# Writing and loading the first head group's rows ahead of the others in an on-chip attention stage

### Which function is being tuned?

```python
x = x + _L1_attn_ref(_layernorm(x, axis=-1), Wq, bq, Wk, bk, Wv, bv, Wo, bo)
# _L1_attn_ref:
q = jnp.einsum('bsd,ed->bse', x, Wq) + bq      # k, v alike
q = q.reshape(b, s, NUM_HEADS, D_K).transpose(0, 2, 1, 3)   # k, v alike
scores = jnp.einsum('bhqd,bhkd->bhqk', q, k) / math.sqrt(D_K)
attn = jax.nn.softmax(scores, axis=-1)
out = jnp.einsum('bhqk,bhkd->bhqd', attn, v)
out = out.transpose(0, 2, 1, 3).reshape(b, s, D_MODEL)
return jnp.einsum('bsd,ed->bse', out, Wo) + bo
```

### What does the change do?

1. SyncE writes the rows of the first four heads (partitions 0 to 31) first: query block 0, the keys, the mids. The mids of the other twelve heads and the first heads' remaining query blocks follow only after all that the first scan needs, the mids apart, has been loaded. The keys and queries of the other heads come last.
2. GpSimd's queue puts the shift of unit 0 ahead of the loads of group 1, the shifts of units 1 and 2 ahead of parts of them, and the 16 bias additions behind the shift of unit 2.
3. The projections use four banks (4, 5, 0, 1) in turn in place of two (4, 5).
4. ScalarE waits for four writes (the other heads' mids and the first heads' queries) before its first absolute value, since that value overwrites the mids.

```diff
+        def proj_bank(n):
+            return bank((4, 5, 0, 1)[n % 4])
+
...
             for n, (side, c) in enumerate(BLOCKS):
-                if n >= 2:
-                    pe.wait_ge(s["low_part"], n - 1)
+                if n >= 4:
+                    pe.wait_ge(s["low_part"], n - 3)
...
-                nc.tensor.matmul(bank(4 + n % 2), WQKV1[:, side * D:(side + 1) * D],
+                nc.tensor.matmul(proj_bank(n), WQKV1[:, side * D:(side + 1) * D],
                                  XT[:, c * BANK:(c + 1) * BANK], start=True, stop=True).then_inc(s["proj_raw"], 1)
...
                 nth = nth_abs(u, at)
+                if nth == 0:
+                    act.wait_ge(s["q_out"], 16 * 4)
                 act.wait_ge(s["abs_raw"], nth + 1)
...
-            pool.wait_ge(s["q_out"], 16 * 2)
+            pool.wait_ge(s["q_out"], 16 * 4)
             for u in range(1, NC):
                 load_queries(u, s["chunks_in"])
-            load_keys(1, s["group_in1"])
-            pool.wait_ge(s["mid_in"], 16 * (K_LOADS + 2))
-            load_mids(1)
-            for u in range(NC, 2 * NC):
-                load_queries(u, s["group_in1"])
-            wait_normed(pool, s, T)
-            for t in range(T):
-                x_tile = X[:, t * P:(t + 1) * P]
-                nc.gpsimd.tensor_tensor(x_tile, x_tile, BO1[:, :], ALU.add).then_inc(s["bo_added"], 1)
             for u in range(UNITS):
                 put_shift(u)
+                if u == 0:
+                    pool.wait_ge(s["k_out"], 16 * (4 + 4))
+                    load_keys(1, s["group_in1"])
+                    pool.wait_ge(s["mid_in"], 16 * (K_LOADS + 2))
+                    load_mids(1)
+                if u < 2:
+                    for v in range(NC + 2 * u, NC + 2 * u + 2):
+                        load_queries(v, s["group_in1"])
+                if u == 2:
+                    wait_normed(pool, s, T)
+                    for t in range(T):
+                        x_tile = X[:, t * P:(t + 1) * P]
+                        nc.gpsimd.tensor_tensor(x_tile, x_tile, BO1[:, :], ALU.add).then_inc(s["bo_added"], 1)
...
         def softmax_sync(sp, s):
-            def rows_out(side, part, first, blocks, done):
+            first_heads, other_heads = slice(0, GH), slice(GH, H)
+
+            def rows_out(side, part, heads, first, blocks, done):
 
                 cols = slice(first * BANK, (first + blocks) * BANK)
-                sp.dma_start([q_dram, k_dram][side][:, part, :, cols],
-                             PARTS[side][:, part, cols]).then_inc(done, 16)
+                sp.dma_start([q_dram, k_dram][side][heads, part, :, cols],
+                             PARTS[side][heads.start * HD:heads.stop * HD, part, cols]).then_inc(done, 16)
+
+            def mids_out(part, heads, done):
+                sp.dma_start(mid_dram[heads, part, :, :], XN[heads.start * HD:heads.stop * HD, 2 * part * BANK:
+                             2 * (part + 1) * BANK]).then_inc(done, 16)
 
             sp.wait_ge(s["low_part"], 1)
             for part in range(2):
-                rows_out(Q_SIDE, part, 0, 1, s["first_out"])
+                rows_out(Q_SIDE, part, first_heads, 0, 1, s["first_out"])
             for first in range(0, NC, 2):
                 sp.wait_ge(s["low_part"], 1 + first + 2)
                 for part in range(2):
-                    rows_out(K_SIDE, part, first, 2, s["k_out"])
+                    rows_out(K_SIDE, part, first_heads, first, 2, s["k_out"])
             sp.wait_ge(s["low_part"], 1 + NC + 2)
             for part in range(2):
-                sp.dma_start(mid_dram.rearrange("h i d n -> i h d n")[part],
-                             XN[:, 2 * part * BANK:2 * (part + 1) * BANK]).then_inc(s["mid_out"], 16)
+                mids_out(part, first_heads, s["mid_out"])
             sp.wait_ge(s["low_part"], len(BLOCKS))
+            sp.wait_ge(s["first_in"], 16 * (K_LOADS + Q_LOADS + 4))
             for part in range(2):
-                rows_out(Q_SIDE, part, 1, NC - 1, s["q_out"])
+                mids_out(part, other_heads, s["q_out"])
+            for part in range(2):
+                rows_out(Q_SIDE, part, first_heads, 1, NC - 1, s["q_out"])
+            for part in range(2):
+                rows_out(K_SIDE, part, other_heads, 0, NC, s["k_out"])
+                rows_out(Q_SIDE, part, other_heads, 0, NC, s["k_out"])
```

More of the change, by code:

```diff
@@ L1117, in softmax_tensor @@
             for n, (side, c) in enumerate(BLOCKS):
-                if n >= 2:
-                    pe.wait_ge(s["low_part"], n - 1)
+                if n >= 4:
+                    pe.wait_ge(s["low_part"], n - 3)
                 if side == MID_SIDE:
                     pe.wait_ge(s["row_consts"], 5)
-                    nc.tensor.matmul(bank(4 + n % 2), half_wk[:, 0:D], XT[:, 2 * BANK:3 * BANK], start=True, stop=False)
-                    nc.tensor.matmul(bank(4 + n % 2), half_wk[:, c * D:(c + 1) * D], XT[:, 3 * BANK:4 * BANK],
+                    nc.tensor.matmul(proj_bank(n), half_wk[:, 0:D], XT[:, 2 * BANK:3 * BANK], start=True, stop=False)
+                    nc.tensor.matmul(proj_bank(n), half_wk[:, c * D:(c + 1) * D], XT[:, 3 * BANK:4 * BANK],
                                      start=False, stop=True).then_inc(s["proj_raw"], 1)
@@ L1194, in softmax_vector @@
                 if BLOCKS[n] == (MID_SIDE, 1):
-                    nc.vector.tensor_tensor(part_of(n, 1), bank(4 + n % 2), part_of(n, 0),
+                    nc.vector.tensor_tensor(part_of(n, 1), proj_bank(n), part_of(n, 0),
                                             ALU.subtract).then_inc(s["low_part"], 1)
                     continue
-                nc.vector.scalar_tensor_tensor(out=part_of(n, 1), in0=bank(4 + n % 2), scalar=bias_of(n),
+                nc.vector.scalar_tensor_tensor(out=part_of(n, 1), in0=proj_bank(n), scalar=bias_of(n),
                                                in1=part_of(n, 0), op0=ALU.add,
@@ L1278, in softmax_scalar @@
                 if BLOCKS[n] == (MID_SIDE, 1):
-                    nc.scalar.activation(part_of(n, 0).bitcast(F32R), bank(4 + n % 2), ACT.Copy).then_inc(s["high_part"], 1)
+                    nc.scalar.activation(part_of(n, 0).bitcast(F32R), proj_bank(n), ACT.Copy).then_inc(s["high_part"], 1)
                     continue
-                nc.scalar.activation(part_of(n, 0).bitcast(F32R), bank(4 + n % 2), ACT.Identity,
+                nc.scalar.activation(part_of(n, 0).bitcast(F32R), proj_bank(n), ACT.Identity,
                                      bias=bias_of(n)).then_inc(s["high_part"], 1)
```

### What did one profiled run look like?

One profiled execution on the slowest core, in us unless ns is written; L12 is line 12 of the kernel. 1 busy time (PEld: TensorE's weight loads), 2 busy tenths in 40 slices (PEclk: granted clock), 3 DMA queues, 4 the chain that ended last, 5 costly groups with the idle time before them and its releaser, 6 DMA issues.

```text
span 1118.6 us, 18235 instructions
## 1 busy us (share of the span) xinstructions
PE 951.7 (85%) x5737; PEld 485.4 (43%) x5738; DVE 782.7 (70%) x1815; ACT 770.1 (69%) x1564; POOL 269.5 (24%) x435
## 2 busy tenths in 40 slices
PE   7788736944969999999999999999999999984592
PEld 4365325922433344444344444444444444343492
DVE  5776723652957898888888898888888888223263
ACT  4554423732126899999999899899899899862271
POOL 3700943423970000009000018000000000002442
PEclk9999967978558999999999999999999999995797
DMA  8700192228750000008000006000000000001123
GB/s 249 94 1 1 28 110 57 60 60 243 113 68 1 2 1 2 1 2 88 2 2 1 2 14 76 2 2 1 2 2 1 2 2 1 2 1 36 53 66 92
DMA packets 58176, 43.04 MB, mean 38 GB/s; under 512 B 17776, under 2 KB 50416, under 8 KB 57584
## 3 DMA queue, kind: packets, MB, share of 16 engines
q0 software_dynamic: 28512, 19.87, 12.5%
q1 hardware_dynamic: 29584, 22.17, 8.0%
HBM read 22.14 MB, written 14.72 MB: 33 GB/s over the span
## 4 chain that ended last, share of the span: by engine, by line
PE 76%; DVE 7%; POOL 7%; DMA 4%; issue 3%; ACT 2%; SPq 0%; DVEq 0%; ACTq 0%; POOLq 0%
PE psum L1158 22%; PE psum L1146 15%; PE psum L1063 13%; PE psum L1067 5%; PE psum L357 4%; PE psum L698 4%; PE psum L709 4%; POOL qk_rows L1397 3%; POOL sorted_in L869 3%; PE psum L282 2%; DMA q_rows<-osb 1%; DVE maxima L1211 1%; PE psum L309 1%; PE psum L295 1%; DVE stats L235 1%
## 5 line engine op out<-in xcount | busy, mean ns | idle before, releaser
L1311 ACT ACTIVATE probs<-psum 128x512 f32<-128x512 f32 x1024 | 530.7, 606 | 65.9 <-PE psum L1146 65.8
L1211 DVE TENSOR_REDUCE maxima<-psum 128x1 f32<-128x512 f32 x768 | 494.0, 685 | 112.1 <-PE psum L1063 90.5
L1063 PE MATMUL psum<-qk_rows 64*128 64x512 f32 x768 | 292.2, 478 | 16.5 <-DMA qk_rows<-k_rows 13.4
L1146 PE MATMUL psum<-qk_rows 64*128 64x512 f32 x1024 | 278.6, 432 | 9.6 <-DMA qk_rows<-shift_parts 9.6
L1158 PE MATMUL psum<-probs,VCUR 128*9 128x512 f32 x2048 | 269.2, 598 | 15.7 <-ACT osb L1294 15.7
L1146 PEld LDWEIGHTS psum<-qk_rows 64*128 64x128 f32 x1024 | 145.3, 186 | 142.2 <-ACT probs L1311 117.9
L1063 PEld LDWEIGHTS psum<-qk_rows 64*128 64x128 f32 x768 | 142.6, 193 | 83.0 <-DVE maxima L1211 36.1
L1411 POOL DMA_DIRECT2D qk_rows<-shift_parts x32 | 17.9, 574 | 540.9 <-DVE shift_parts L1234 540.9
L1303 ACT ACTIVATE XN<-psum 128x512 f32<-128x512 f32 x128 | 76.6, 598 | 63.0 <-PE psum L1067 59.4
L1067 PE MATMUL psum<-mid_rows,qk_rows 64*128 64x512 f32 x256 | 119.8, 474 | 0.0
L282 PE MATMUL psum<-ones 128*128 128x512 bf16 x69 | 29.8, 613 | 86.8 <-DMA sorted_in<-arena,dest 49.9
(11 more groups left out here) (179 smaller groups left out, 821.1 us busy)
## 6 DMA issues: line engine op xcount, KB each, us to landing
qk_rows<-q_rows POOLq DMA_DIRECT2D x128, 32.0 KB, 2.7
qk_rows<-k_rows POOLq DMA_DIRECT2D x16, 256.0 KB, 8.1
sorted_in<-osb SPq DMA_DIRECT2D x2, 1548.0 KB, 16.8
arena<-sorted_in SPq DMA_DIRECT2D x48, 64.5 KB, 1.8
W<-w SPq DMA_DIRECT2D x1, 2048.0 KB, 8.7
XT<-y_rows SPq DMA_DIRECT2D x8, 256.0 KB, 3.9
k_rows<-osb SPq DMA_DIRECT2D x4, 512.0 KB, 5.8
qk_rows<-zero_rows POOLq DMA_DIRECT2D x16, 128.0 KB, 2.9
```

Of the source, the lines that this page charges most:

```text
L1063: nc.tensor.matmul(max_bank(u, at), queries, KS[rows_of(j, KFULL), at_k:at_k + BANK], start=True, stop=True).then_inc(s["max_raw"], 1)
L1146: nc.tensor.matmul(bank(i % SCORE_BANKS), KS[rows_of(j, KFULL), at_k:at_k + P], QS[rows_of(j, KFULL), at_q:at_q + BANK], start=True, stop= ...
L1211: nc.vector.tensor_reduce(maxima[:, to:to + 1], max_bank(u, at), AX.X, ALU.max).then_inc(s["max_read"], 1)
L1311: nc.scalar.activation(probs[:, slot * BANK:(slot + 1) * BANK], bank(i % SCORE_BANKS), ACT.Exp, scale=SCALE).then_inc(s["exp_done"], 1)
```

### How fast was the old version?

| | before |
|---|---|
| time, median of 3 runs | 1116.97 us (1116.94 to 1117.08) |
| the profiled execution's own time | 1120.43 us |
| its span | 1118.6 us |
| TensorE busy | 951.7 us (85%) |
| VectorE busy | 782.7 us (70%) |
| ScalarE busy | 770.1 us (69%) |
| GpSimd busy | 269.5 us (24%) |
| chain that ended last | PE 76%, DVE 7%, POOL 7%, DMA 4%, issue 3%, ACT 2% |

### Did it help?

The kernel now needs 1.1% less time.

| | before | after |
|---|---|---|
| time, median | 1117.08 us (5 executions, 1116.94 to 1123.16) | 1105.13 us (5 executions, 1099.99 to 1109.21) |
| ratio | | 0.9885 (95%: 0.9841 to 0.9929) |
| the profiled execution | 1120.43 us, span 1118.6 us | 1099.99 us, span 1098.1 us |
| GpSimd's share of the chain that ended last | 7% | 3% |

The change makes the kernel faster by 12 us. Timed again beside 15 executions of before (median 1119.15 us) the changed kernel took 1104.74 us, a ratio of 0.9878 (0.9855 to 0.9900), 14.4 us less. The forecast was 1094 us.

What follows compares the result with a forecast made beforehand. The prediction took two TensorE waits before the first scores, for keys and unit 0's shift, as the bound; savings of 22 us, a 0.5 us charge and 1.5 us for the clock gave 1094 us, range 1088 to 1100.

Steps and rivals of the forecast that it cites:

- a little for the clock: Scan and first scores: a shorter wait may keep TensorE's clock up, giving 2 to 6 us, of which 1.5 us was counted.
- the 12.1 us for the shift's wait: Before the first scores: unit 0's shift, ready at 316.17 but issued at 328.31, loses this wait almost whole.
- the 10 us for the keys' wait: Before unit 0's scan: key loads issued some 3.5 us earlier and landing faster start the scan near 267, 10 us earlier.
- The key loads' landing: Before unit 0's scan: free of the large writes, key loads land in 7 to 8 us instead of about 14.
- The four banks: Projections: four banks take 1 to 2 us off, most of it hidden behind the query and key loads.
- The charge for the work that was moved back: Units of about 40 us: loads and additions moved beside them, not needed at once, were charged 0.5 us.

### Why was the prediction wrong?

The direction and both places were right: the kernel was held twice ahead of its first scores, by the loads of the keys and by the shift of unit 0, which stood behind unrelated work in GpSimd's queue. (The scan finds the largest score of every query; the shift is what VectorE makes of it, and the scores can't start before it is loaded. Unit 0 is the first four heads, a head group, with the first 512 queries.) The sizes weren't: 22 us and a little for the clock were forecast, which gave 1094 us, and the kernel took 1105.13 and 1104.74 us, 12.0 and 14.4 us less than before. Two terms of the sum failed: the 12.1 us for the shift's wait, of which 8.2 to 9.8 us were gained, and the 10 us for the keys' wait, of which 4.6 to 6.1 us were gained.

**The main cause of the gain is the new order of GpSimd's queue**, with the shift of unit 0 ahead of the second head group's loads and the 16 bias additions. With that order alone, rows written as before and two projection banks, the kernel took 1107.33 us, 11.8 us less than before, where the whole change gave 14.4 us beside it. With the rows split by head group and four banks but the old order it gained nothing: 1123.23 us against 1119.15 us, since the first shift then still stood behind loads and additions until 88.8 us after the attention's start (85.6 and 87.3 us before the change). The earlier scan is worth something only where the order is new too: 2.6 us between the medians (1107.33 less 1104.74).

**The shift's wait was counted whole, and part of it is work.** The forecast took the 12.1 us from the shift being ready (316.17) to its issue (328.31) as gained almost in full. But TensorE has tiles of the next unit's scan in its program ahead of the first score. They were hidden in the old wait, ending at about 321.3, and are exposed now: from the shift (309.53) to the first score (314.49) TensorE is busy all 5.0 us, while the shift's own way to the scores took 2.7 us where nothing stood in between. From scan to scores the change took off 9.8 us by one trace of before (53.7 to 43.8) and 8.2 us by another (52.0 to 43.8). A wait on the chain shrinks only to the next thing that ends behind it. The program's order, read next to the idle time of 9.64 us on TensorE's own row, would have put the gain near that 9.64 us: 9.8 us were gained against that trace, and 8.2 us against the other, where the idle time was 8.02 us.

**The key loads' landing was taken from the wrong number.** That they go out 3.5 us earlier was right (3.7 us, from 22.1 to 18.4 us behind the attention's start). That the scan could then start 7 to 8 us later in place of about 14 was not: from first issue to first tile it took 11.9 us, and 12.3 us in a second trace. The 7 to 8 us are what a single load takes in the median; the scan needs the last of four that are issued over 2 us and share the engines. The profile of each kernel has it for all 16 key loads, before and then changed:

```profile
DMA to landing us min/median/max: 4.5/8.1/12.7
```

```profile
DMA to landing us min/median/max: 4.5/7.7/10.3
```

In both the longest is in the first group. Group 2's four key loads, more than 220 us later, when no rows are written, took 4.5, 7.1 and 9.6 us (shortest, median, longest) in either kernel. So with the large writes away the longest load took 2.4 us less (12.7 less 10.3; 12.2 less 10.7 by the second traces), and most of its time is there without them. In the changed kernel the loads ran at 127 to 192 GB/s with the DMA share at 0.97 to 1.27, in the quiet stretch (the last line) at 134 GB/s with 1.06:

```profile
260.00:265.00 5.00, 0.32 (x3) 0.12 (x2) 0.00 (x0) 2.14 (x4) 2.78 (x6) 1.00 1.27 192
265.00:270.00 5.00, 0.00 (x0) 0.00 (x0) 0.00 (x0) 0.00 (x0) 0.00 (x0) 0.55 0.97 127
...
486.00:491.00 5.00, 4.29 (x28) 2.15 (x24) 4.37 (x9) 4.60 (x10) 5.00 (x11) 1.00 1.06 134
```

Moving 0.25 MB of zeros out from ahead of the keys didn't shorten the landing. So the first wait gave 4.6 to 6.1 us and not 10 (the scan started 35.2 to 36.3 us behind the attention's start in three traces with the old writes and two banks, and 30.3 and 30.6 us in the two of the changed kernel); why the loads run no faster than this wasn't tested.

**The four banks were not hidden, and they were worth more than forecast.** The forecast put most of their 1 to 2 us behind the query loads. From the first projection to VectorE's last low part it takes 15.1 us with two banks and 12.0 us with four, 3.1 us less. With all of the change but two banks the scan started 32.4 us behind the attention's start, with four 30.3 and 30.6, and with two GpSimd waited 1.18 us for the key writes. So 1.8 to 2.1 us of the first wait's gain are theirs by the traces; the times (1106.01 against 1104.74 us) can't tell it.

**The clock gave nothing that could be counted on.** The forecast added 1.5 us for a clock that might stay up. It fell in the shorter wait as in the long one, at 265.5 with TensorE idle since about 260, and stayed at 1.2 GHz through the whole scan, until 323.5. The scan takes as long as before (38.8 us from its first tile to the shift, 277.33 to 316.17 before, 270.68 to 309.53 after). The Trainium skill, "TensorE: Matmul & The Clock Gate", section "What's actually happening", describes a clock gate that goes by how busy TensorE has been recently. The drop in the idle stretch agrees with it. The same section of the Trainium skill says that activity releases the throttle, and there the scan differs: by the profile TensorE was busy for 37.2 us of it, and the clock stayed at 1.2 GHz.

**The charge for the work that was moved back was needless but small.** The forecast charged 0.5 us. With loads and additions beside units 0 to 3, from the shift of unit 1 to the last layer it took 634.0 to 634.9 us in every kernel, and unit 0 took 40.2 to 42.0 us.

**The baseline.** The rows came from an execution of 1120.43 us, and the savings read in it were taken from a median of 1116.97 us. In the second trace of before the stretch from scan to scores is 1.6 us shorter and all behind the attention's start 5.1 us shorter.

What stays open: by the traces the change is worth 4.6 to 6.1 us ahead of the scan and 8.2 to 9.8 us from there to the scores, 12.8 to 15.9 us in all, beside 12.0 and 14.4 us measured; the layers ahead of the attention alone move its start by up to 4.7 us from one trace to another. The last layer, which the change doesn't touch, takes 107.8 to 108.2 us in the five traces with the new order and 109.7 to 110.7 us in the three without. Of that 0.9 us stand at one place that the forecast didn't have: GpSimd starts the layer's first scatter (L869) 0.47 us behind the start of the cast that it waits for (L755) in all five traces with the new order, and 1.38 or 1.39 us behind it in all three with the old one. GpSimd's timeline, before and then changed:

```profile
1025.11 1.06 POOL L869 DMA_INDIRECT sorted_in<-arena,dest  x1 [16.97 <-DVE tile_expert L764]
```

```profile
1004.92 1.05 POOL L869 DMA_INDIRECT sorted_in<-arena,dest  x1 [14.80 <-DVE dest L755]
```

The casts started at 1023.73 and 1004.45. Why the two orders differ there wasn't tested.

### What carries over to other kernels?

When a wait behind a queue is to be removed, ask what the waiting engine has in its own program ahead of the instruction that waits: its own idle time (9.64 us here), not the delay of the producer (12.1 us), tells the gain. For a group of transfers take the landing of the last one, from the first issue, and look at the same loads in a quiet stretch of the trace before blaming the neighbours: here the last one took 12.7 us beside the writes, 10.3 us without them and 9.6 us in the quiet stretch. And an order of work in a queue is worth trying alone before tensors are split for it: here it gave most of the gain (11.8 of 14.4 us), and the split without it gave none (1123.23 us against 1119.15 us).

### What did the runs show of the hardware that was not expected?

The writes of the first four heads keep about a quarter of the DMA engines busy. The DMA view of 250 to 258 us (queue: packets, MB, share of 16 engines), the kernel before and then the changed one:

```profile
q1 hardware_dynamic: 632, 1.81, 72.7%
```

```profile
q1 hardware_dynamic: 224, 0.69, 23.4%
```

A quarter of the heads is written, 0.69 MB in 8 us against 1.81 MB, and the rate falls from 226 to 86 GB/s, so these writes end late enough to hold the key loads as soon as anything else ahead of them is moved (by 1.38 us with unit 0's zero rows loaded early). Fewer bytes alone would lower the mean share too, to about 28% (72.7% times 0.69/1.81), so the mean doesn't settle it. The single microseconds do: between 250 and 261 the share of these writes is 11 to 26% in every one in the changed kernel, and before the change it reaches 102% in one of them. The Trainium skill, "DMA: Bandwidth & Descriptors", section "Why a DMA increments its semaphore by 16 and not by 1", says that a transfer is spread over the largest number of engines up to 16 that divides the slowest dimension of both its access patterns. The DRAM side of these writes has four heads as its slowest dimension, and sixteen before, and the other side 32 and 128 partitions: 4 of 16 engines are 25%, and the shares of 22 to 26% from 250 to 257 agree with it. A layout that spreads them wider wasn't tried.
